# Wide attention of a four-layer block: products of rounded parts, and value products over four query blocks

**Profile.** How to read it: one execution, slowest core, us unless ns; L and a number is a source line. 1 busy time by engine, 2 the same in 40 slices (tenths; PEclk the granted TensorE clock), 3 DMA queues, 4 the chain that set the end, 5 groups by cost and what they waited for, 6 DMA issues and landing times. The chain is left out here.

```text
span 1805.7 us, 48183 instructions
## 1 busy us (share of the span) xinstructions
PE 1639.5 (91%) x19082; PEld 1047.6 (58%) x19082; DVE 1503.7 (83%) x2238; ACT 1255.6 (70%) x2481; POOL 783.7 (43%) x1501
## 2 busy tenths in 40 slices
PE   5599999999976999999999649999999999999965
PEld 3366666676665877877677423444444444444544
DVE  7699999999766999987555669999999999999835
ACT  6488888888843444454333537898898989898955
POOL 5488888888835010000000233444444444444446
PEclk9699999999966999999999877999999999999978
DMA  7522232323162566653000161111121121112021
GB/s 246 202 80 85 88 95 85 94 87 94 57 138 57 95 89 95 91 89 54 1 1 0 70 250 38 59 52 60 53 72 52 59 67 57 55 58 68 28 75 47
DMA packets 119908, 141.86 MB, mean 79 GB/s; under 512 B 22221, under 2 KB 80778, under 8 KB 119690
## 3 DMA queue, kind: packets, MB, share of 16 engines
q1 hardware_dynamic: 119258, 138.79, 29.9%
q10 hardware_dynamic: 432, 0.07, 0.0%
HBM read 92.70 MB, written 44.98 MB: 76 GB/s over the span
## 5 line engine op out<-in xcount | busy, mean ns | idle before, releaser
L887 DVE TENSOR_REDUCE heads_mx<-heads_psM 128x1 f32<-128x1024 f32 x512 | 602.1, 1219 | 48.3 <-PE heads_psM L978 32.0
L958 ACT ACTIVATE heads_probs<-heads_psS 128x512 f32<-128x512 f32 x1024 | 546.0, 600 | 77.2 <-PE heads_psS L1001 71.2
L927 POOL TENSOR_TENSOR heads_masked<-heads_probs,g_tri 128x128 f32<-128x128 f32 x512 | 234.4, 458 | 359.3 <-ACT heads_probs L958 359.2
L653 POOL TENSOR_TENSOR heads_probs<-heads_probs,one_ebias 128x256 f32<-128x256 f32 (+1 forms) x512 | 342.6, 696 | 77.9 <-ACT heads_probs L685 77.5
L614 DVE TENSOR_REDUCE heads_mx<-heads_psM 128x1 f32<-128x1024 f32 (+7 forms) x512 | 349.5, 749 | 24.9 <-PE heads_psM L696 23.1
L685 ACT ACTIVATE heads_probs<-heads_psS 128x512 f32<-128x512 f32 x576 | 316.2, 602 | 69.5 <-PE heads_psS L696 64.2
L978 PE MATMUL heads_psM<-three_kS,three_qS 48*128 48x512 bf16 x1024 | 230.1, 394 | 20.9 <-PEq L1969 12.1
L1001 PE MATMUL heads_psS<-three_qS,three_kS 50*128 50x512 bf16 x1024 | 237.7, 388 | 0.7 <-ACT heads_probs L958 0.3
L1509 ACT ACTIVATE trees_hid_hi<-trees_hid 128x512 fp32r<-128x512 f32 x192 | 121.7, 634 | 152.4 <-DVE trees_hid L1530 151.3
L1530 DVE SCALAR_TENSOR_TENSOR trees_hid<-trees_psH,g_b,trees_chosen 128x512 f32<-128x512 f32 x192 | 143.8, 749 | 32.4 <-DMA trees_chosen<-leaf_choice 15.3
L1026 PE MATMUL heads_psO<-heads_probs,heads_ones_only 128*32 128x128 f32 x1920 | 162.0, 284 | 0.0
(11 more groups left out here) (253 smaller groups left out, 3134.4 us busy)
## 6 DMA issues: line engine op xcount, KB each, us to landing
trees_chosen<-leaf_choice SPq DMA_DIRECT2D x96, 256.0 KB, 7.3
head_outputs<-g_small SPq DMA_DIRECT2D x128, 128.0 KB
one_qS<-q_parts SPq DMA_DIRECT2D x128, 96.0 KB
one_kS<-k_parts SPq DMA_DIRECT2D x128, 96.0 KB
three_qS<-q_parts SPq DMA_DIRECT2D x128, 96.0 KB
three_kS<-k_parts SPq DMA_DIRECT2D x128, 96.0 KB
q_parts<-g_w SPq DMA_DIRECT2D x8, 768.0 KB, 4.5
k_parts<-g_w SPq DMA_DIRECT2D x8, 768.0 KB, 6.0
```

Of the source, the lines that this page charges most:

```text
L653: pool.tensor_tensor(pr[:, a:a + w], pr[:, a:a + w], bass.AP(eb.tensor, eb.offset + NEAR - 1, [list(eb.ap[0]), [-1, w]]), ALU.mult).then_i ...
L887: dve.tensor_reduce(mx[:, n % 2, k:k + 1], psM[k % 2][:, :], AXX, ALU.max, negate=True).then_inc(max_taken, 1)
L927: pool.tensor_tensor(masked[n % 2][:, kb, :], probs[n % 2][:, kb, kb * P:(kb + 1) * P], g["tri"][:, 0:P], ALU.mult).then_inc(near_done, 1)
L958: act.activation(probs[n % 2][:, kb, h * CH:(h + 1) * CH], ring.bank(i)[:, :], ACT.Exp).then_inc(slot_taken, 1)
```

**Starting point.**

| what | value |
|---|---|
| time, median of 3 runs | 1803.59 us (1802.31 to 1805.47) |
| the profiled execution: its own time, its span | 1807.43 us, 1805.7 us |
| first and last work of `attend_wide` in the trace | 854.88 us, 1009.06 us |
| mean granted TensorE clock: whole span; 850 to 1010 us | 0.945; 0.98 |
| 850 to 1010 us, busy: TensorE, VectorE, ScalarE, GpSimd | 148.72, 80.63, 57.63, 4.17 us |
| exponential of 128x1024 and reading its sum (ScalarE, L1678) | 1109 ns, 201 ns |
| x update of 128x128 (VectorE, L1654) | 351 ns |
| in `trees`, 128x512: copy to fp32r (ScalarE, L1509); rest to fp32r (VectorE, L1537); the same kind of operation from PSUM (VectorE, L1530) | 634; 698; 749 ns |
| GpSimd, 128x1024: copy to fp32r (L1429); rest to fp32r (L1431) | 1039 and 1542 ns; 2361 and 2727 ns |

**Task.**

```python
q = _fff(x, q_node_w, ...); k = _fff(x, k_node_w, ...); v = _fff(x, v_node_w, ...)   # (4, 1024, 128) each
scale = 1.0 / np.sqrt(LATENT).astype(np.float32)                                      # LATENT = 128
attn = jax.nn.softmax(jnp.einsum('bqd,bkd->bqk', q, k) * scale, axis=-1)
return jnp.einsum('bqk,bkd->bqd', attn, v)
```

**Modification.** Queries, keys, values and transposed probabilities are each split into a rounded part (`hi`, type fp32r) and the rounded rest (`lo`); each product becomes three: hi by hi, hi by lo, lo by hi. The value product has the values as the stationary side and the transposed probabilities of four query blocks (512 columns) as the moving side; its result has the columns on the partitions, so that ScalarE copies it out and TensorE transposes it back. The values of four blocks are multiplied while the next four blocks are scored. The hardware loop is gone: all 32 blocks are written out, with scores two blocks ahead across batches too. GpSimd splits queries and values per half batch and keys per batch; the first queries and keys are split by ScalarE and VectorE. In the diff below the removed lines, shown above, are left out inside the functions, as are empty lines.

```diff
-    probs = [m.sb(f"probs{i}", [P, T]) for i in range(2)]
-    turned = [m.sb(f"turned{i}", [P, T]) for i in range(2)]
-    mx, nmx, den, rden = m.sb("mx", [P, 2]), m.sb("nmx", [P, 2]), m.sb("den", [P, 2]), m.sb("rden", [P, 2])
+    GQ = 4
+    NGR = NT // GQ
+    KPQ = TPB // GQ
+    q_hi, q_lo = ([m.sb(f"{name}{u}", [P, CH], F32R) for u in range(2)] for name in ("q_hi", "q_lo"))
+    k_hi, k_lo = ([m.sb(f"{name}{u}", [P, T], F32R) for u in range(2)] for name in ("k_hi", "k_lo"))
+    v_hi, v_lo = ([m.sb(f"{name}{u}", [P, KHALF, D], F32R) for u in range(3)] for name in ("v_hi", "v_lo"))
+    t_hi, t_lo = ([m.sb(f"{name}{u}", [P, TPB, CH], F32R) for u in range(2)] for name in ("t_hi", "t_lo"))
+    spare = [g["w_raw"][:, i, :].bitcast(F32) for i in range(2)]
+    probs = [spare[i][:, 0:T] for i in range(2)]
+    yT = spare[0][:, T:T + CH]
+    mx, nmx, den, rden = (spare[1][:, T + i * NT:T + (i + 1) * NT] for i in range(4))
     psS = [m.ps(f"psS{i}", [P, T]) for i in range(2)]
-    psT = m.ps("psT", [P, 2, CH])
-    psY = m.ps("psY", [P, CH])
...
+    psT = m.ps("psT", [P, TPB, P])
+    psY, psX = m.ps("psY", [P, CH]), m.ps("psX", [P, GQ, D])
...
+            def score(n):
+                j, b = n // GQ, n // TPB
+                if n == 0:
+                    pe.wait_ge(qk_first, 2)
+                elif n % GQ == 0:
+                    pe.wait_ge(q_ready, j)
+                if n and n % TPB == 0:
+                    pe.wait_ge(k_ready, b)
+                if n >= 2:
                     pe.wait_ge(exp_done, n - 1)
+                high, low = (of[j % 2][:, n % GQ * P:(n % GQ + 1) * P] for of in (q_hi, q_lo))
                 for h in range(2):
+                    out, keys = psS[n % 2][:, h * CH:(h + 1) * CH], slice(h * CH, (h + 1) * CH)
+                    pe.matmul(out, high, k_hi[b % 2][:, keys], start=True, stop=False)
+                    pe.matmul(out, high, k_lo[b % 2][:, keys], start=False, stop=False)
+                    last = pe.matmul(out, low, k_hi[b % 2][:, keys], start=False, stop=True)
                 last.then_inc(scored, 1)
+            def turn(n):
                 pe.wait_ge(exp_done, n + 1)
                 for h in range(2):
+                    if n >= 1:
+                        pe.wait_ge(lo_taken, 2 * (n - 1) + h + 1)
+                    for kb in range(h * KHALF, (h + 1) * KHALF):
+                        last = pe.transpose(psT[:, kb, :], probs[n % 2][:, kb * P:(kb + 1) * P], g["identf"][:, :])
                     last.then_inc(flipped, 1)
+            def value(r, i):
+                j = r // 2 * 2 + i // 2
+                if i % 2 == 0:
+                    pe.wait_ge(v_ready, j + 1)
+                if i == 0:
+                    pe.wait_ge(lo_taken, 2 * GQ * (r + 1))
+                    if r >= 1:
+                        pe.wait_ge(y_taken, r)
+                for kb in range(i * KPQ, (i + 1) * KPQ):
+                    high, low = (of[j % 3][:, kb % KHALF, :] for of in (v_hi, v_lo))
+                    pe.matmul(psY[:, :], high, t_hi[r % 2][:, kb, :], start=kb == 0, stop=False)
+                    pe.matmul(psY[:, :], high, t_lo[r % 2][:, kb, :], start=False, stop=False)
+                    last = pe.matmul(psY[:, :], low, t_hi[r % 2][:, kb, :], start=False, stop=kb == TPB - 1)
+                last.then_inc(used, 1)
+            def back(r):
+                pe.wait_ge(y_taken, r + 1)
+                if r >= 1:
+                    pe.wait_ge(added, GQ * r)
+                for i in range(GQ):
+                    last = pe.transpose(psX[:, i, :], yT[:, i * P:(i + 1) * P], g["identf"][:, :])
+                last.then_inc(backed, 1)
...
+            score(0)
+            score(1)
+            for n in range(NT):
+                turn(n)
+                if n + 2 < NT:
+                    score(n + 2)
+                r, i = n // GQ - 1, n % GQ
+                if r >= 0:
+                    value(r, i)
+                if r >= 1 and i == 0:
+                    back(r - 1)
+            back(NGR - 2)
+            for i in range(GQ):
+                value(NGR - 1, i)
+            back(NGR - 1)
         @block.gpsimd
+            def split(src, hi, lo, high, count, done):
+                pool.tensor_copy(hi, src).then_inc(high, 1)
+                pool.wait_ge(high, count)
+                pool.tensor_tensor(lo, src, hi.bitcast(F32), ALU.subtract).then_inc(done, 1)
+            def queries(j):
+                if j >= 2:
+                    pool.wait_ge(scored, GQ * (j - 1))
+                split(q_of(j), q_hi[j % 2][:, :], q_lo[j % 2][:, :], q_high, j, q_ready)
+            def keys(b):
+                if b >= 2:
+                    pool.wait_ge(scored, TPB * (b - 1))
+                split(k_of(b), k_hi[b % 2][:, :], k_lo[b % 2][:, :], k_high, b, k_ready)
+            def values(j):
+                if j >= 3:
+                    pool.wait_ge(used, ((j - 3) // 2 * 2 + 1) * GQ + (j - 3) % 2 * 2 + 2)
+                split(v_of(j), v_hi[j % 3][:, :, :], v_lo[j % 3][:, :, :], v_high, j + 1, v_ready)
+            values(0)
+            for j in range(1, 2 * B):
+                if j % 2 == 0:
+                    keys(j // 2)
+                queries(j)
+                values(j)
         @block.vector
+            def first(src, hi, lo, high):
+                dve.wait_ge(high, 1)
+                dve.scalar_tensor_tensor(lo, src, 1.0, hi.bitcast(F32), ALU.mult, ALU.subtract).then_inc(qk_first, 1)
+            def shift(n):
+                dve.wait_ge(scored, n + 1)
+                dve.tensor_reduce(mx[:, n:n + 1], psS[n % 2][:, :], AXX, ALU.max).then_inc(max_taken, 1)
+                dve.wait_ge(max_taken, n + 1)
+                dve.tensor_scalar(nmx[:, n:n + 1], mx[:, n:n + 1], -SC, None, ALU.mult).then_inc(shift_ready, 1)
+            def low(n, h):
+                r, kbs, qs = n // GQ, slice(h * KHALF, (h + 1) * KHALF), slice(n % GQ * P, (n % GQ + 1) * P)
+                dve.wait_ge(hi_taken, 2 * n + h + 1)
+                dve.scalar_tensor_tensor(t_lo[r % 2][:, kbs, qs], psT[:, kbs, :], 1.0, t_hi[r % 2][:, kbs, qs].bitcast(F32),
+                                         ALU.mult, ALU.subtract).then_inc(lo_taken, 1)
+            def finish(r):
+                dve.wait_ge(exp_done, GQ * (r + 1))
+                dve.reciprocal(rden[:, r * GQ:(r + 1) * GQ], den[:, r * GQ:(r + 1) * GQ]).then_inc(rden_ready, 1)
+                dve.wait_ge(rden_ready, r + 1)
+                dve.wait_ge(backed, r + 1)
+                for i in range(GQ):
+                    n = r * GQ + i
+                    dve.scalar_tensor_tensor(g["x"][:, n, :], psX[:, i, :], rden[:, n:n + 1], g["x"][:, n, :], ALU.mult, ALU.add).then_inc(added, 1)
+            first(q_of(0), q_hi[0][:, :], q_lo[0][:, :], q_first)
+            first(k_of(0), k_hi[0][:, :], k_lo[0][:, :], k_first)
+            shift(0)
+            shift(1)
+            for n in range(NT):
+                low(n, 0)
+                low(n, 1)
+                if n + 2 < NT:
+                    shift(n + 2)
+                r, i = n // GQ - 1, n % GQ
+                if r >= 1 and i == 0:
+                    finish(r - 1)
+            finish(NGR - 2)
+            finish(NGR - 1)
         @block.scalar
+            def exponentials(n):
+                act.wait_ge(shift_ready, n + 1)
+                if n >= 2:
+                    act.wait_ge(flipped, 2 * (n - 1))
+                act.activation(probs[n % 2][:, :], psS[n % 2][:, :], ACT.Exp, bias=nmx[:, n:n + 1], scale=SC,
+                               accum_out=den[:, n:n + 1]).then_inc(exp_done, 1)
+            def high(n, h):
+                r, kbs, qs = n // GQ, slice(h * KHALF, (h + 1) * KHALF), slice(n % GQ * P, (n % GQ + 1) * P)
+                act.wait_ge(flipped, 2 * n + h + 1)
+                if r >= 2 and n % GQ == 0 and h == 0:
+                    act.wait_ge(used, GQ * (r - 1))
+                act.activation(t_hi[r % 2][:, kbs, qs], psT[:, kbs, :], ACT.Copy).then_inc(hi_taken, 1)
+            def keep(r):
+                act.wait_ge(used, GQ * (r + 1))
+                if r >= 1:
+                    act.wait_ge(backed, r)
+                act.activation(yT[:, :], psY[:, :], ACT.Copy).then_inc(y_taken, 1)
+            act.activation(q_hi[0][:, :], q_of(0), ACT.Copy).then_inc(q_first, 1)
+            act.activation(k_hi[0][:, :], k_of(0), ACT.Copy).then_inc(k_first, 1)
+            exponentials(0)
+            for n in range(NT):
+                high(n, 0)
+                high(n, 1)
+                if n + 1 < NT:
+                    exponentials(n + 1)
+                r, i = n // GQ - 1, n % GQ
+                if r >= 0 and i == GQ - 1:
+                    keep(r)
+            keep(NGR - 1)
...
                 phase("trees", trees)
-                phase("wide", attend_wide)
+            phase("wide", attend_wide)
         with nc.cleanup_on_exit(), ExitStack() as three:
```

(39 more changed lines are left out.)

**After the run.** New time over old: 0.9894, so faster.

| | before | after |
|---|---|---|
| time, median | 1803.51 us (1802.31 to 1805.47, 4 runs) | 1784.93 us (1781.05 to 1786.14, 4 runs) |
| the profiled execution: its own time, its span | 1807.43, 1805.7 us | 1783.86, 1782.1 us |
| `attend_wide`, from the end of the last copy of `trees` to the end of the last x update | 854.12 to 1009.06: 154.94 us | 851.76 to 985.18: 133.42 us |
| from there to the end of the span | 796.6 us | 796.9 us |

The ratio is 0.9894, with a 95% interval of 0.9878 to 0.991: 18.6 us less, 16.2 to 22.0 by the interval. The stage in the profiled executions is 21.5 us shorter. Before it they differ by 2.4 us, where the program is the same, and behind it by 0.3 us.

A forecast was written before the change was run, and what follows sets the result against it. TensorE was taken to bound the stage at 3.75 us a block; 7.3, 13.6, 105 and about 8 us made 134 us, 20 less, with 2 given back: 1785.5 us, 1780 to 1796 us in 8 cases of 10.

The forecast's parts named there:

- TensorE bounds: Wide attention stage: TensorE sets the pace, needing about 3.72 us a block after the change instead of 4.38.
- the first four blocks: Opening blocks of the stage, without value products: paced by copies and exponential at 3.4 us each, 13.6 us.
- fp32r products go at the pace of the stage before it: Scores and value products: six 512-column products each per block, 0.227 us apiece as in `trees`, 1.36 us for each six.
- The other engines stay below: Steady blocks: VectorE needs 3.3 us a block and GpSimd some 11 of a batch's 30 us, below TensorE.
- the chain over copies and exponential: From one block's transposes over two copies and the exponential to the next transposes: 0.75 + 2 x 0.64 + 1.3 = 3.3 us.
- The start: Stage work before the first transposes: splitting, scores, maximum and shift, and exponential, 7.3 us together.
- The first scores: Score products before the first transposes of the stage: 1.4 us.
- the first split: Splitting the first queries and keys into rounded parts before any scores: 3.2 us.
- The tail: End of the stage: last value group, its copy, transposes back and updates add about 8 us.
- The sum: Whole stage after the change: 134 us, 20 less than before.
- stalls: Allowance on the stage's predicted saving of 20 us: 2 us given back.
- The way to the other side: TensorE pauses in the opening four blocks, clock falls to 1.2 GHz: eight blocks cost 28 us, near 1813 us; slower: 4%.

**Why the prediction was right.**

The main cause of the measured outcome: TensorE bounds the wide attention, and the three rounded fp32r products of 512 columns, about 0.23 us each, cost 0.68 us where one float32 product costs 0.86 us. A block of 128 queries fell from 4.38 to 3.735 us. With every product put back to float32 in the otherwise changed kernel, and so without the splits, the stage took 148.9 us instead of 133.4: the rounded products, with what their splits cost, are 15.5 of the 21.5 us that the stage gained. The loop written out, with the copy of the queries that it needed gone, is 9.3 us (154.9 to 145.6 with that alone), and the grouping over four blocks by itself takes 3.3 us back (145.6 to 148.9). Each of these stages is read from one execution.

The stage in parts, in us, from the trace: the block count times the pace of a block stands for the last 28 blocks.

| | before | after | difference |
|---|---|---|---|
| end of the stage before to the first transposes | 8.46 | 10.06 | +1.6 |
| the first four blocks, transposes to transposes | 17.50 | 11.70 | -5.8 |
| 28 blocks at 4.38 and at 3.735 us | 122.6 | 104.6 | -18.1 |
| rest: batch borders before, last value group after | 6.3 | 7.1 | +0.7 |
| sum | 154.9 | 133.4 | -21.5 |

(The differences are taken before rounding.)

- **TensorE bounds, and fp32r products go at the pace of the stage before it.** In the stage before it such a product of 512 columns took 0.227 us. Forecast from that were 3.72 us of work and 3.75 us a block; measured 3.735 us, over 14.94 us for four blocks. With the scores alone in float32 it was 4.09 us, and the same with the values alone. This carried the forecast. The Trainium skill, on the page FP8 and Floating Point Precision, section TensorE Precision Notes, puts a true FP32 product at four passes through the array. The traces agree, if an fp32r product is one pass: 1.72 us for two float32 products of 512 columns, 0.86 us each, is 3.8 times the 0.227 us of an fp32r product.
- **The other engines stay below.** Forecast 3.3 us for VectorE and for the chain over copies and exponential; measured 2.9 us for VectorE and 2.93 us a block for the chain, in the first four blocks, where it sets the pace. Both were priced some 10% too high: a rest (the subtraction that leaves the `lo` part) of 128x512 took 685 ns and not 750, and two copies one after the other 1.09 us and not 1.28. The four blocks took 11.7 us against 13.6 forecast.
- **The start was priced too low.** Forecast 7.3 us from the first work to the first transposes; measured 9.3 us (852.53 to 861.82). Two terms were too small. The first scores took 3.0 us and not 1.4: the first score products ran at 1.2 GHz, at 0.43 us each, until about 860 us, though the trace before showed a granted clock of 0.55 there as well. And the first split took 3.6 us and not 3.2, with VectorE's rest of the first keys at 1.95 us beside GpSimd's work. The miss of 2.0 us is made good by chance, by the 1.9 us that the first four blocks were priced too high.
- **The tail.** Forecast 8 us on top of the 28 blocks; measured 7.1.
- **The sum.** Forecast 134 us from first to last work of the stage; measured 132.65 us. From that sum 2 us were given back for stalls that the stage does not have. The forecast time, 1785.5 us, is 0.6 us from the measured 1784.93 us, but that close only by chance: the interval of the ratio spans 5.8 us (16.2 to 22.0 us less), and the stage gained 21.5 us where the median of the runs fell by 18.6.
- **The way to the other side, a lower clock for eight blocks (28 us more), did not come.** TensorE was busy for 8.24 of 10 us in the first four blocks after 864 us, and the granted clock stayed at 1.00 there and for the rest of the stage.

One thing the forecast took over unasked, that the value products must be 512 columns wide. With products of 128 columns, and nothing else changed in what is computed, the kernel took 1822 us, slower than before the change.

**What to carry to other kernels.**

Where TensorE bounds a stage with float32 products and the accuracy of rounded parts is enough, price three fp32r products at the pace that the same trace shows elsewhere, and only at full width: here one of 512 columns cost 0.23 us and one of 128 columns 0.11 us. A regrouping that costs time by itself (3.3 us here) can be what makes the cheap form possible, so judge the parts together. Price the start of a stage apart from its steady pace, with the clock that the trace shows there and with the engines that work side by side.

**What the runs showed of the hardware.**

**The pace of narrow fp32r products is not set by their columns alone.** 24 products of 128 columns took 2.63 us (931.84 to 934.47), 0.11 us each, where a quarter of a 512-column product would be 0.057 us. In the kernel before, the 8 float32 value products of a block stand as 16 rows of 128 columns in the trace, and these went at 1.78 / 16 = 0.11 us too. The Trainium skill, on the page TensorE: Matmul & The Clock Gate, section LDWEIGHTS, gives a weight load as its columns divided by 1.2, in ns, by which 128 columns are 107 ns. The pace of 0.11 us agrees with it, but no run here varied the load apart from the product.

**Side by side at the start of the stage, GpSimd was held up by VectorE, and VectorE probably by GpSimd.** The timeline after the change (start us, length us, idle us before it in brackets):

```profile
853.20 0.69 DVE L1696 SCALAR_TENSOR_TENSOR wide_q_lo<-g_qkT,wide_q_hi 128x512 fp32r<-128x512 f32 x1 [4.43 <-ACT wide_q_hi L1761]
853.22 1.79 POOL L1665 TENSOR_TENSOR wide_v_lo<-g_v_tok,wide_v_hi 128x512 fp32r<-128x512 f32 x1
...
854.14 1.95 DVE L1696 SCALAR_TENSOR_TENSOR wide_k_lo<-g_qkT,wide_k_hi 128x1024 fp32r<-128x1024 f32 x1 [0.25 <-ACT wide_k_hi L1762]
854.96 1.60 POOL L1663 CAST wide_q_hi<-g_qkT 128x512 fp32r<-128x512 f32 x1
...
856.74 0.63 PE L1604 MATMUL wide_psS<-wide_k_lo,wide_q_hi 128*128 128x512 f32 x1
857.17 0.63 PE L1605 MATMUL wide_psS<-wide_k_hi,wide_q_lo 128*128 128x512 f32 x1
...
857.86 0.61 POOL L1663 CAST wide_v_hi<-g_v_tok 128x512 fp32r<-128x512 f32 x1
...
858.55 1.28 POOL L1665 TENSOR_TENSOR wide_v_lo<-g_v_tok,wide_v_hi 128x512 fp32r<-128x512 f32 x1
```

GpSimd's rest ended at 855.01 us and VectorE's 1.08 us later, at 856.09 us; GpSimd's copy, begun meanwhile, ended 0.47 us after that and took 1.60 us, where the same copy takes 0.61 us at 857.86. GpSimd's rest at 853.22, begun 0.02 us after VectorE's first one, took 1.79 us, where it takes 1.28 us at 858.55. In the kernel whose scores alone were put back to float32, VectorE splits nothing at the start, and GpSimd's same first rest took 1.27 us:

```profile
851.17 1.27 POOL L1656 TENSOR_TENSOR wide_v_lo<-g_v_tok,wide_v_hi 128x512 fp32r<-128x512 f32 x1
```

So for GpSimd the delay is shown, with and without VectorE's rests beside it. For VectorE it is inferred: its rest of 1024 columns took 1.95 us, 2.8 times the 0.69 us of its rest of 512. The Trainium skill, on the page SBUF — State Buffer, section Who interferes with whom, says that a VectorE instruction with two SBUF inputs contends with a GpSimd instruction that reads SBUF, that the lock on the ports which the two share is exclusive, and that the order of issue decides who blocks. The trace agrees: GpSimd's copy began 0.05 us before its own rest is shown to end, ran 2.6 times as long as alone, and ended 0.47 us after VectorE's instruction. The first scores waited for that VectorE instruction, so up to 0.9 us of the start (855.01 less 854.14) may be this; VectorE's rest of the first keys with GpSimd idle beside it was not tried.

**The granted clock at the start differed.** It was 0.5 to 0.6 until 860 us in the kernel before and the changed one, where TensorE had been idle for 2.5 and 5.0 us ahead of the first scores. In three other kernels the first scores began 0.8 us after the last copy of `trees`, and TensorE had been idle for 1.44 us in each. With the scores alone put back to float32 the clock stayed at 1.00; with the loop alone written out it was 0.74 and 0.83 in the same stretches, and with all products float32 0.85 and 0.72. The busy times by stretch, first in the kernel before, then with float32 scores, then with the loop alone:

```profile
854.80:860.00 5.20, 4.02 (x5) 1.85 (x6) 0.20 (x1) 1.28 (x1) 1.04 (x1) 0.55 0.00 0
```

```profile
847.00:851.00 4.00, 1.87 (x9) 0.98 (x8) 0.00 (x0) 1.72 (x3) 0.52 (x1) 1.00 0.00 0
851.00:855.00 4.00, 3.18 (x8) 1.14 (x6) 2.16 (x3) 1.80 (x3) 3.76 (x6) 1.00 0.00 0
```

```profile
847.00:851.00 4.00, 2.56 (x7) 1.32 (x8) 0.00 (x0) 1.88 (x2) 0.00 (x0) 0.74 0.00 0
851.00:855.00 4.00, 3.38 (x7) 1.15 (x5) 1.96 (x3) 0.85 (x1) 0.00 (x0) 0.83 0.00 0
```

The scores of the first two blocks took 3.67 us at the full clock and 5.31 and 5.37 us otherwise. The same float32 scores and the same pause came out either way, and the first transposes came 5.50 and 6.92 us after `trees` with float32 scores and with all products float32, so a start can differ by some 1.4 us with the clock; the runs do not say what decides.
